# A graph attention layer on one core: x's first two tiles on two DMA queues, and W_sa's rest moved to the last passes of two tiles

## The chip, the cores and the metric

The kernel runs on one core of one Trainium2 chip. The metric is the device time of one execution in microseconds (us); lower is better. A core has five engines with a queue of instructions each: PE (matrix multiplication, with its weight loads shown apart as PEld), DVE (vector), ACT (scalar), POOL (GpSimd) and SP (which here only issues DMAs). Engines wait for each other on semaphores. Data lie in SBUF, matrix products in the banks of PSUM, and DMA engines bring data from the chip's memory.

## What is computed

x has 2048 rows (nodes) of 256, adj is a 2048 x 2048 matrix of zeros and ones, stored in bfloat16; the reference calls the layer with adj for both of its adjacency inputs. Cut to what matters:

```python
attn_a = sigmoid(concatenate([adj @ x, x], axis=1) @ Wa.T + ba)
attn_b = sigmoid(concatenate([adj @ x, x], axis=1) @ Wb.T + bb)
h = x @ W_sa
s_left, s_right = h @ a_sa[0, :256], h @ a_sa[0, 256:]
scores = s_left[:, None] + s_right[None, :]
e = where(adj != 0, exp(-leaky_relu(scores, 0.01)), 0.0)
attn = e / (sum(e, axis=1, keepdims=True) + 1e-05)
x_a = attn @ h
x_b = adj @ (x @ W_gcnb) + b_gcnb
x = layernorm(x + sigmoid(attn_a * x_a + attn_b * x_b))
```

## The kernel before

The nodes are 16 tiles of 128 rows. The kernel has a head (the first part, in which x is turned and multiplied by the weights) and a long main part, in which PE multiplies the adjacency blocks and the attention blocks with what the head has made. The change is in the head alone.

**Split operands.** A 32-bit operand is split into a rounded upper part ("hi") and a rest ("lo"), so that three passes (hi x hi, hi x lo, lo x hi) give a product with nearly the full 32 bits. `w_hi` and `w_lo` are the parts of the weights `w_raw`, `xT_hi` and `xT_lo` (names `e_hi` and `e_lo` in the profile, whose memory they share) those of the turned x. A pass of one tile is two matrix instructions, one for each half of the 256 features.

**A tile's way through the head.** `transpose_x(t)` turns tile t on PE (L321, two instructions, into a bank `tr`); ACT rounds it (L509), DVE makes its rest (`split_x`, L661). `project_g(t)` multiplies it by W_gcnb and the gates' columns (three passes: `leading_g`, `multiply_lo`, `rest_g`; L362 for passes with `w_hi`, L369 for the pass with `w_lo`), and `project_e(t)` by W_sa and two score columns. Then `take_y` and `scale_node`, `take_h` copy the results out on ACT (L522, L513, L518) and DVE (L673 to L674, L666 to L667) into `y` and `h`.

**The first four tiles** (`HEAD` = 4) are written out by hand, in PE's order: 14 matrix instructions on zeros (`keep_busy(WARM[0])`, L374), `transpose_x(0)`, two more on zeros, the gates' rows turned (L382), `transpose_x(1)`, one more on zeros, the leading passes of g for tiles 0 and 1, their `w_lo` passes, `transpose_x(2)` and `(3)`, and so on until the four `project_e`. The banks `tr[2]` and `tr[3]` take the turned tiles 2 and 3, then the products e of tiles 0 and 1, then the turned tiles 6 and 7; `transpose_x(7)` therefore waits until `take_h(1)` on DVE is done:

```python
if HEAD + 2 <= t < HEAD + 4:
    pe.wait_ge(h_lo_ready, t - HEAD - 1)
```

**Where the weights' rests come from.** POOL makes W_gcnb's rest (L283) and then W_sa's (L288). The score columns of `w_raw` are four products of W_sa with `a_spread` (a_sa copied to every partition; it lies in `expo`), which DVE makes (`multiply_a`, L702); DVE also splits these columns (L715 makes the upper part, L717 the rest). POOL starts L288 after the last of the four products.

**The loads.** SP issues, in this order: x's first pair of tiles, the rows of the gates, a_sa, x's second pair, then the other pairs, each waiting for the pair two before it. ACT issues W_gcnb and then W_sa.

Of the kernel before, what the change touches and what calls it, by code (L numbers as in the profile page):

```python
# [17 lines left out]
def gnn_layer(nc, x, adj, W_sa, a_sa, W_gcnb, b_gcnb, Wa, ba, Wb, bb, out):  # L18
# [13 lines left out]
    FIRST = PRO  # L32
    HEAD = 4
    LAST = TILES - 1
    WARM = (14, 2, 1)
    PAIRS = TILES // 2


# [18 lines left out]
    with ExitStack() as ctx:  # L57
# [60 lines left out]
        a_in = sem("a_in")  # L118
        biases_in = sem("biases_in")
        x_loaded = [sem(f"x_loaded{i}") for i in range(PAIRS)]  # L120
        adj_loaded = [sem(f"adj_loaded{i}") for i in range(ADJ_IN)]
        turned = [sem(f"turned{i}") for i in range(ADJ_TURNED)]
        stored = [sem(f"stored{i}") for i in range(ROWS)]
# [91 lines left out]
        @block.sync  # L215
        def _(sp):

            nc.sync.dma_start(x_in[:, 0], x_pairs[0]).then_inc(x_loaded[0], 16)
            nc.sync.dma_start(gate_rows[0:2 * KC, :],
                              Wa.rearrange("o (c p) -> (o c) p", p=P)).then_inc(gate_rows_in, 16)  # L220
            nc.sync.dma_start(gate_rows[2 * KC:4 * KC, :],
                              Wb.rearrange("o (c p) -> (o c) p", p=P)).then_inc(gate_rows_in, 16)
            nc.sync.dma_start(a_spread, a_sa.partition_broadcast(P)).then_inc(a_in, 16)
            for n in range(1, PAIRS):
                if n >= 2:
                    sp.wait_ge(x_loaded[n - 2], LOADED)
                nc.sync.dma_start(x_in[:, n], x_pairs[n]).then_inc(x_loaded[n], 16)
            nc.sync.dma_start(bias_row[:], b_gcnb.partition_broadcast(P)).then_inc(biases_in, 16)
            nc.sync.dma_start(gate_bias[:, 0:1], ba.partition_broadcast(P)).then_inc(biases_in, 16)
            nc.sync.dma_start(gate_bias[:, 1:2], bb.partition_broadcast(P)).then_inc(biases_in, 16)  # L230

            def turn_adj(t):
                sp.wait_ge(adj_loaded[t % ADJ_IN], LOADED * (t // ADJ_IN + 1))
                if t >= ADJ_TURNED:
                    for parity in range(2):
                        sp.wait_ge(adjT_ready[parity], QPT // 2 * (t - ADJ_TURNED + 1))
                nc.sync.dma_start_transpose(adj_turned[:, t % ADJ_TURNED],
                                            adj_in[:, t % ADJ_IN]).then_inc(turned[t % ADJ_TURNED], 16)

            def store_row(t):  # L240
                sp.wait_ge(out_ready, t + 1)
                nc.sync.dma_start(out_rows[t], row[:, t % ROWS]).then_inc(stored[t % ROWS], 16)

            for t in range(2 * ADJ_TURNED):
                turn_adj(t)
            for t in range(TILES):
                store_row(t)
                if t + 2 * ADJ_TURNED < TILES:
                    turn_adj(t + 2 * ADJ_TURNED)
            for s in range(ROWS):  # L250
                sp.wait_ge(stored[s], LOADED * (TILES // ROWS))
# [57 lines left out]
        def _(pe):  # L309

            def transpose_x(t):
                if t % 2 == 0:
                    pe.wait_ge(x_loaded[t // 2], LOADED)
                if t >= PRO:
                    pe.wait_ge(xT_lo_ready, t - PRO + 1)
                if HEAD + 2 <= t < HEAD + 4:
                    pe.wait_ge(h_lo_ready, t - HEAD - 1)
                if t == SPREAD_AT + 5:
                    pe.wait_ge(sl_spread, 1)
                for k in range(KC):  # L320
                    last = nc.tensor.transpose(tr[t % PRO][:, k * P:(k + 1) * P],  # L321
                                               x_in[:, t // 2, t % 2, k * P:(k + 1) * P], ident[:])
                last.then_inc(xT_tr, 1)
# [14 lines left out]

            def rest_g(t):
                pe.wait_ge(xT_lo_ready, t + 1)  # L340
                multiply_hi(bank_g(t), xT_lo, t, C_G, G_COLS, False).then_inc(proj_g_done, 1)

            def project_e(t):
                if t < 2:
                    pe.wait_ge(xT_lo_ready, t + 3)
                elif t < HEAD:
                    pe.wait_ge(y_lo_ready, t - 1)
                else:
                    pe.wait_ge(h_lo_ready, t - 1)
                if t == 0:  # L350
                    pe.wait_ge(w_sa_hi, 1)
                    pe.wait_ge(small_hi, 2)
                multiply_hi(bank_e(t), xT_hi, t, 0, E_COLS, True)
                if t == 0:
                    pe.wait_ge(w_sa_lo, 1)
                    pe.wait_ge(score_w_lo, 1)
                multiply_lo(bank_e(t), t, 0, E_COLS)
                multiply_hi(bank_e(t), xT_lo, t, 0, E_COLS, False).then_inc(proj_e_done, 1)

            def multiply_hi(ps, xt, t, col, cols, first):  # L360
                for k in range(KC):
                    last = nc.tensor.matmul(ps[:, 0:cols], xt[:, t % PRO, k * P:(k + 1) * P],  # L362
                                            w_hi[:, k, col:col + cols], start=(first and k == 0),
                                            stop=(not first and k == KC - 1))
                return last

            def multiply_lo(ps, t, col, cols):
                for k in range(KC):
                    nc.tensor.matmul(ps[:, 0:cols], xT_hi[:, t % PRO, k * P:(k + 1) * P], w_lo[:, k, col:col + cols],  # L369
                                     start=False, stop=False)  # L370

            def keep_busy(count):
                for _ in range(count):
# [6 lines left out]
            keep_busy(WARM[1])  # L380
            pe.wait_ge(gate_rows_in, 2 * LOADED)
            nc.tensor.transpose(tr[3][:, 0:4 * KC], gate_rows[:], ident[0:4 * KC, 0:4 * KC]).then_inc(gate_cols_tr, 1)  # L382
            transpose_x(1)
            keep_busy(WARM[2])
            leading_g(0)
            leading_g(1)
            pe.wait_ge(gate_w_lo, 1)
# [11 lines left out]
                rest_g(t)  # L399
            transpose_x(4)  # L400
            transpose_x(5)
            for t in range(HEAD):
                project_e(t)

            def spread_sl(grp):
# [97 lines left out]
        def _(act):  # L503
# [25 lines left out]
            def node_tile(t):  # L529
# [10 lines left out]
                if t > SPREAD_AT:  # L540
                    first_exponential(t - SPREAD_AT - 1)

            nc.scalar.dma_start(w_raw[:, :, C_G:C_G + D],
                                W_gcnb.rearrange("(k p) d -> p k d", p=P)).then_inc(w_gcnb_in, 16)
            nc.scalar.dma_start(w_raw[:, :, 0:D], W_sa.rearrange("(k p) d -> p k d", p=P)).then_inc(w_sa_in, 16)
            split_x(0)
            split_x(1)
# [103 lines left out]
        def _(dve):  # L651
# [57 lines left out]
            for k in range(KC):  # L709
                for side in range(2):  # L710
                    multiply_a(k, side)
            for t in range(2, HEAD):
                split_x(t)
            dve.wait_ge(score_w, 2 * KC)
            nc.vector.tensor_copy(w_hi[:, :, C_LR:C_LR + 2], w_raw[:, :, C_LR:C_LR + 2]).then_inc(small_hi, 1)  # L715
            dve.wait_ge(small_hi, 2)
            nc.vector.tensor_tensor(w_lo[:, :, C_LR:C_LR + 2], w_raw[:, :, C_LR:C_LR + 2],  # L717
                                    w_hi[:, :, C_LR:C_LR + 2].bitcast(F32), ALU.subtract).then_inc(score_w_lo, 1)
            for t in range(HEAD):
                take_y(t)  # L720
            take_h(0)
# [186 lines left out]
```

## Time and profile before

| | us |
|---|---|
| device time, median of 3 runs | 193.82 |
| lowest and highest of the 3 | 193.46 and 193.86 |
| the profiled execution, device time | 193.32 |
| its span, first to last instruction of the program | 191.5 |
| PE busy in that span | 184.6 |

The profile is of one execution. The span is what its trace shows; the device time holds 1.8 us more, which lie around the span. The profiled execution was 0.5 us below the median of the runs. PE is busy for 96% of the span, and the main part begins some 30 us after the start.

### The profile page before, as it was taken

The page shows a single profiled execution, that of the slowest core. Times are in us where ns is not written, and L with a number is a line of the kernel's source. Part 1 is how long each engine was busy: PE and PEld are TensorE (multiplying, and loading weights), DVE is VectorE, ACT ScalarE, POOL GpSimd, SP SyncE. Part 2 cuts the span into 40 slices and gives each one's busy share as a digit, 9 for nine tenths or more (in the row PEclk, how much of TensorE's full clock was granted, in tenths as well). Part 3 has the DMA queues.
Part 4 walks back from the last instruction along what each step waited for, and adds up shares of the span by engine and source line. Part 5 has one row for each costly group of instructions (what it writes and reads, how often), then busy time and mean ns, then how long its engine had stood idle before and what let it go on. Part 6 is the DMA issues. An engine that isn't in the chain of part 4 may idle for free.

```text
span 191.5 us, 4363 instructions
## 1 busy us (share of the span) xinstructions
PE 184.6 (96%) x1527; PEld 183.7 (96%) x1527; DVE 160.4 (84%) x460; ACT 141.3 (74%) x337; POOL 53.3 (28%) x75
## 2 busy tenths in 40 slices
PE   7999999999999999999999999999999999999980
PEld 7899999999999999999999999999999999999970
DVE  0898899799999999888898888888888989897653
ACT  2578989999978988787878787788787878642320
POOL 1530011011260614333333333333313131323131
PEclk9999999999999999999999999999999999999997
DMA  6779899999999795959697968575905000000100
GB/s 177 238 153 240 180 207 158 63 183 145 216 193 205 159 181 108 178 91 142 108 123 128 118 134 154 97 153 98 153 27 113 27 0 27 5 27 0 33 27 27
DMA packets 41398, 22.97 MB, mean 120 GB/s; under 512 B 34312, under 2 KB 39072, under 8 KB 41376
## 3 DMA queue, kind: packets, MB, share of 16 engines
q1 hardware_dynamic: 38352, 12.99, 35.7%
q0 software_dynamic: 2480, 9.18, 29.5%
q10 hardware_dynamic: 544, 0.52, 0.8%
q8 instruction: 12, 0.20, 0.4%
q14 instruction: 10, 0.08, 0.1%
HBM read 20.58 MB, written 2.11 MB: 118 GB/s over the span
## 4 chain that ended last, share of the span: by engine, by line
PE 96%; DVE 1%; POOLq 0%; issue 0%; ACT 0%; POOL 0%
PE acc_e L463 16%; PE acc_g L439 16%; PE acc_e L456 16%; PE acc_e L458 15%; PE acc_g L442 15%; PE acc_e L362 4%; PE acc_g L362 4%; PE acc_e L369 2%; PE tr L321 2%; PE acc_g L374 2%; PE acc_g L369 2%; PE tr L471 1%; PE acc_g L437 1%; PE tr L362 1%; POOLq L57 0%; DVE row L875 0%
## 5 line engine op out<-in xcount | busy, mean ns | idle before, releaser
L439 PE MATMUL acc_g<-y,adjT 128*128 128x260 f32 x256 | 64.3, 283 | 0.0
L456 PE MATMUL acc_e<-h,e_hi 128*128 128x258 f32 x256 | 62.3, 281 | 0.0
L458 PE MATMUL acc_e<-h,e_hi 128*128 128x256 f32 x240 | 60.0, 282 | 0.0
L442 PE MATMUL acc_g<-y,adjT 128*128 128x256 f32 x240 | 59.5, 280 | 0.0
L587 ACT CAST e_hi<-e_full 128x512 fp32r<-128x512 f32 x64 | 39.7, 620 | 26.5 <-PE acc_e L463 25.1
L569 ACT ACTIVATE expo<-sl_row,score_n 128x256 f32<-128x256 f32 x112 | 50.5, 499 | 0.1
L756 DVE TENSOR_TENSOR e_lo<-e_full,e_hi 128x512 fp32r<-128x512 f32 x64 | 44.0, 688 | 7.3 <-ACT e_hi L587 7.0
L439 PEld LDWEIGHTS acc_g<-y,adjT 128*128 128x128 f32 x256 | 48.2, 188 | 0.0
L456 PEld LDWEIGHTS acc_e<-h,e_hi 128*128 128x128 f32 x256 | 47.7, 190 | 0.0
L442 PEld LDWEIGHTS acc_g<-y,adjT 128*128 128x128 f32 x240 | 45.4, 189 | 0.0
L458 PEld LDWEIGHTS acc_e<-h,e_hi 128*128 128x128 f32 x240 | 45.1, 188 | 0.0
L736 DVE SCALAR_TENSOR_TENSOR e_full<-adjT,expo 128x512 f32<-128x512 f32 x64 | 43.9, 687 | 0.4 <-issue 0.2
L463 PE MATMUL acc_e<-h,e_lo 128*128 128x258 f32 x256 | 41.1, 282 | 0.0
L463 PEld LDWEIGHTS acc_e<-h,e_lo 128*128 128x128 f32 x256 | 35.2, 189 | 0.0
L270 POOL TENSOR_TENSOR rstd<-moments,norm_consts 128x1 f32<-128x1 f32 x16 | 3.0, 187 | 90.4 <-DVE moments L819 90.4
L279 POOL TENSOR_SCALAR row<-row,moments,rstd 128x256 f32<-128x256 f32 x15 | 22.2, 1480 | 1.6
L580 ACT CAST adjT<-adj_turned 128x512 fp32r<-128x512 bf16 x32 | 19.4, 606 | 0.2 <-PE acc_g L442 0.2
L266 POOL DMA_DIRECT2D adj_in<-in_adj_dram x16 | 9.8, 612 | 30.3 <-DMA adj_turned<-adj_in 29.7
L273 POOL TENSOR_TENSOR rstd<-rstd,norm_consts 128x1 f32<-128x1 f32 x16 | 14.4, 901 | 1.3
L748 DVE CAST adjT<-adj_turned 128x512 fp32r<-128x512 bf16 x32 | 13.5, 421 | 0.0
L606 ACT ACTIVATE row<-row 128x256 f32<-128x256 f32 x16 | 6.5, 405 | 4.3 <-DVE row L875 2.9
L806 DVE SCALAR_TENSOR_TENSOR row<-acc_e,gates,row 128x256 f32<-128x256 f32 x16 | 7.7, 484 | 1.8
(96 smaller groups left out, 221.3 us busy)
## 6 DMA issues: line engine op xcount, KB each, us to landing
adj_in<-in_adj_dram POOLq DMA_DIRECT2D x16, 512.0 KB, 6.5
x_in<-in_x_dram SPq DMA_DIRECT2D x8, 256.0 KB, 4.1
out_dram<-row SPq DMA_DIRECT2D x16, 128.0 KB, 1.7
sl_row<-sl_dram POOLq DMA_DIRECT2D x1, 768.0 KB, 5.1
w_raw<-in_L_gnn_W_gcnb_dram ACTq DMA_DIRECT2D x1, 256.0 KB, 3.9
w_raw<-in_L_gnn_W_sa_dram ACTq DMA_DIRECT2D x1, 256.0 KB, 4.1
expo<-in_L_gnn_a_sa_dram SPq DMA_DIRECT2D x1, 256.0 KB, 4.3
adj_turned<-adj_in SPq DMA_TRANSPOSE x16, 5.7
```

Source lines behind the costliest of these rows:

```text
L279: nc.gpsimd.tensor_scalar(row[:, t % ROWS], row[:, t % ROWS], moments[:, t % ROWS, 0:1], rstd[:, t % 2], ALU.subtract, ALU.mult).then_inc( ...
L362: last = nc.tensor.matmul(ps[:, 0:cols], xt[:, t % PRO, k * P:(k + 1) * P], w_hi[:, k, col:col + cols], start=(first and k == 0), stop=(no ...
L439: last = nc.tensor.matmul(ps_g[:, 0:D + 4], blk, y[:, j, HI_PASS_G], start=(j == 0), stop=(j == TILES - 1))
L442: last = nc.tensor.matmul(ps_g[:, FEAT], blk, y[:, j, LO_PASS], start=False, stop=False, skip_group_check=True)
L456: nc.tensor.matmul(ps_e[:, 0:D + 2], blk, h[:, j, HI_PASS_E], start=(j == 0), stop=False)
L458: nc.tensor.matmul(ps_e[:, FEAT], blk, h[:, j, LO_PASS], start=False, stop=False, skip_group_check=True)
L463: last = nc.tensor.matmul(ps_e[:, 0:D + 2], e_lo[:, n % E, b * P:(b + 1) * P], h[:, j, HI_PASS_E], start=False, stop=(j == TILES - 1))
L569: last = nc.scalar.activation(expo[:, grp % 2, j], sl_row[:, GT * P * grp:GT * P * (grp + 1)], ACT.Exp, bias=score_n99[:, j, 1:2])
L580: nc.scalar.copy(adjT[:, n % ADJ_T].rearrange("p (b i) -> p b i", b=QB), adj_turned[:, tile % ADJ_TURNED, q * QB:(q + 1) * QB]).then_inc(a ...
L587: nc.scalar.copy(e_hi[:, n % E], e_full[:, n % FULL]).then_inc(e_hi_ready, 1)
L736: nc.vector.scalar_tensor_tensor(out=e_full[:, n % FULL].rearrange("p (b i) -> p b i", b=QB), in0=adjT[:, n % ADJ_T].bitcast(F32).rearrang ...
L756: nc.vector.tensor_tensor(e_lo[:, n % E], e_full[:, n % FULL], e_hi[:, n % E].bitcast(F32), ALU.subtract).then_inc(e_lo_ready, 1)
```

## The change

The change loads x's first two tiles apart, tile 0 on SP's queue and tile 1 on ACT's, between W_gcnb and W_sa, with a semaphore of its own; x's second pair still follows a_sa on SP's queue. It takes 3 of the 14 instructions on zeros away and puts the one on zeros that stood behind `transpose_x(1)` ahead of it. It moves the pass with `w_lo` to the end of `project_e`, for tiles 0 and 1 behind the other passes of both. On DVE it moves the split of the score columns ahead of the splits of tiles 2 and 3.

```diff
-    WARM = (14, 2, 1)
+    WARM = (11, 2, 1)
...
-            nc.sync.dma_start(x_in[:, 0], x_pairs[0]).then_inc(x_loaded[0], 16)
+            nc.sync.dma_start(x_in[:, 0, 0], x[0:P]).then_inc(x_loaded[0], 16)
...
             nc.sync.dma_start(a_spread, a_sa.partition_broadcast(P)).then_inc(a_in, 16)
-            for n in range(1, PAIRS):
-                if n >= 2:
-                    sp.wait_ge(x_loaded[n - 2], LOADED)
+            nc.sync.dma_start(x_in[:, 1], x_pairs[1]).then_inc(x_loaded[1], 16)
+            for n in range(2, PAIRS):
+                sp.wait_ge(x_loaded[n - 2], LOADED)
                 nc.sync.dma_start(x_in[:, n], x_pairs[n]).then_inc(x_loaded[n], 16)
...
+                if t == 1:
+                    pe.wait_ge(x_second_in, LOADED)
...
                 multiply_hi(bank_e(t), xT_hi, t, 0, E_COLS, True)
+                multiply_hi(bank_e(t), xT_lo, t, 0, E_COLS, False)
+                if t >= 2:
+                    rest_e(t)
+
+            def rest_e(t):
                 if t == 0:
                     pe.wait_ge(w_sa_lo, 1)
                     pe.wait_ge(score_w_lo, 1)
-                multiply_lo(bank_e(t), t, 0, E_COLS)
-                multiply_hi(bank_e(t), xT_lo, t, 0, E_COLS, False).then_inc(proj_e_done, 1)
+                multiply_lo(bank_e(t), t, 0, E_COLS, True).then_inc(proj_e_done, 1)
...
+            keep_busy(WARM[2])
             transpose_x(1)
-            keep_busy(WARM[2])
...
-            for t in range(HEAD):
+
+            for t in range(2):
+                project_e(t)
+            for t in range(2):
+                rest_e(t)
+            for t in range(2, HEAD):
                 project_e(t)
...
                                 W_gcnb.rearrange("(k p) d -> p k d", p=P)).then_inc(w_gcnb_in, 16)
+
+            nc.scalar.dma_start(x_in[:, 0, 1], x[P:2 * P]).then_inc(x_second_in, 16)
             nc.scalar.dma_start(w_raw[:, :, 0:D], W_sa.rearrange("(k p) d -> p k d", p=P)).then_inc(w_sa_in, 16)
...
-            for t in range(2, HEAD):
-                split_x(t)
             dve.wait_ge(score_w, 2 * KC)
...
+            for t in range(2, HEAD):
+                split_x(t)
```

The left out lines hand the flag that ends a bank's group of passes to the pass that is now the last.

On DVE, from the last product of the score columns (ISA, L702 before and L717 in the change) on, the order before is:

```order
L702 ISA e_full,w_raw<-w_raw,expo 128x256
L702 ISA w_raw 128x1
L661 TENSOR_TENSOR e_lo<-tr,e_hi 128x256 [waits xT_hi_ready] x2
L715 CAST w_hi<-w_raw 128x2x2 [waits score_w]
L717 TENSOR_TENSOR w_lo<-w_raw,w_hi 128x2x2 [waits small_hi]
L673 COPY small_g<-acc_e 128x4 [waits y_hi_ready]
```

and in the change:

```order
L717 ISA e_full,w_raw<-w_raw,expo 128x256
L717 ISA w_raw 128x1
L728 CAST w_hi<-w_raw 128x2x2 [waits score_w]
L730 TENSOR_TENSOR w_lo<-w_raw,w_hi 128x2x2 [waits small_hi]
L676 TENSOR_TENSOR e_lo<-tr,e_hi 128x256 [waits xT_hi_ready] x2
L688 COPY small_g<-acc_e 128x4 [waits y_hi_ready]
```

The two splits of tiles 2 and 3 (L661, L676 in the change) have gone behind the two instructions on the score columns.

On PE, where e of tiles 0 and 1 is made (bank `tr`; `w_hi,e_lo` is the pass with x's rest, `w_lo,e_hi` the pass with the weights' rest), the order before is:

```order
L362 MATMUL tr<-w_hi,e_hi 128x258 [waits small_hi,w_sa_hi,xT_lo_ready]
L362 MATMUL tr<-w_hi,e_hi 128x258
L369 MATMUL tr<-w_lo,e_hi 128x258 [waits score_w_lo,w_sa_lo]
L369 MATMUL tr<-w_lo,e_hi 128x258
L362 MATMUL tr<-w_hi,e_lo 128x258 x2
L362 MATMUL tr<-w_hi,e_hi 128x258 [waits xT_lo_ready]
L362 MATMUL tr<-w_hi,e_hi 128x258
L369 MATMUL tr<-w_lo,e_hi 128x258 x2
L362 MATMUL tr<-w_hi,e_lo 128x258 x2
```

and in the change:

```order
L369 MATMUL tr<-w_hi,e_hi 128x258 [waits small_hi,w_sa_hi,xT_lo_ready]
L369 MATMUL tr<-w_hi,e_hi 128x258
L369 MATMUL tr<-w_hi,e_lo 128x258 x2
L369 MATMUL tr<-w_hi,e_hi 128x258 [waits xT_lo_ready]
L369 MATMUL tr<-w_hi,e_hi 128x258
L369 MATMUL tr<-w_hi,e_lo 128x258 x2
L376 MATMUL tr<-w_lo,e_hi 128x258 [waits score_w_lo,w_sa_lo]
L376 MATMUL tr<-w_lo,e_hi 128x258 x3
```

Tile 0's last instruction was the sixth of these twelve and is now the tenth; tile 1's is the twelfth in both.

## Rows read from the trace of the kernel before

**Rows 1.** The page's chain that ended last: share of the span by engine.

```profile
PE 96%; DVE 1%; POOLq 0%; issue 0%; ACT 0%; POOL 0%
```

**Rows 2.** Timeline of PE in the head: start us, us, engine, line, operation.

```profile
1.17 3.36 PE L374 MATMUL acc_g<-e_hi 128*128 128x256 f32 x14 [1.17 <-DVE e_hi L688]
...
5.75 0.99 PE L362 MATMUL acc_e<-w_hi,e_hi 128*128 128x260 f32 x4
6.66 0.72 PE L369 MATMUL acc_e<-w_lo,e_hi 128*128 128x260 f32 x4
7.22 0.60 PE L321 MATMUL tr<-ident,x_in 128*128 128x128 f32 x4
...
9.13 0.64 PE L362 MATMUL acc_g<-w_hi,e_lo 128*128 128x260 f32 x4
...
9.96 0.48 PE L362 MATMUL tr<-w_hi,e_hi 128*128 128x258 f32 x2
...
10.53 0.40 PE L362 MATMUL tr<-w_hi,e_lo 128*128 128x258 f32 x2
...
12.97 0.65 PE L321 MATMUL tr<-ident,x_in 128*128 128x128 f32 x4
```

**Rows 3.** Timeline of SP: issues of a_sa (L223) and x's second pair (L227).

```profile
1.98 0.36 SPq L223 DMA_DIRECT2D expo<-in_L_gnn_a_sa_dram  x1
2.38 0.43 SPq L227 DMA_DIRECT2D x_in<-in_x_dram  x1
```

**Rows 4.** The page's DMA issues: count, KB each, us to landing.

```profile
expo<-in_L_gnn_a_sa_dram SPq DMA_DIRECT2D x1, 256.0 KB, 4.3
```

**Rows 5.** Line L227, only the issue at 2.38 (x's second pair).

```profile
DMA to landing us min/median/max: 4.6/4.6/4.6
```

**Rows 6.** Stretches: busy time by engine; last PEclk, DMA share and GB/s.

```profile
3.30:4.20 0.90, 0.90 (x6) 0.90 (x5) 0.00 (x0) 0.00 (x0) 0.00 (x0) 1.00 1.09 381
7.00:8.00 1.00, 1.00 (x11) 1.00 (x10) 1.00 (x6) 0.36 (x2) 0.00 (x0) 1.00 0.06 22
```

**Rows 7.** Timeline of DVE and POOL in the head.

```profile
4.65 0.43 DVE L692 CAST w_hi<-w_raw 128x512 fp32r<-128x512 f32 x1 [3.53 <-DMA w_raw<-in_L_gnn_W_gcnb_dram]
...
5.24 1.28 POOL L283 TENSOR_TENSOR w_lo<-w_raw,w_hi 128x512 fp32r<-128x512 f32 x1 [3.69 <-DVE w_hi L692]
...
5.72 0.92 DVE L661 TENSOR_TENSOR e_lo<-tr,e_hi 128x256 fp32r<-128x256 f32 x2
...
6.55 0.41 DVE L702 CUSTOM_DVE_ANT_0 e_full<-w_raw,expo 128x256 f32<-128x256 f32 x1
...
7.92 0.09 DVE L702 DVE_READ_ACCUMULATOR2_ANT w_raw<- 128x1 f32 x1
...
8.05 0.76 DVE L661 TENSOR_TENSOR e_lo<-tr,e_hi 128x256 fp32r<-128x256 f32 x2
...
8.16 1.29 POOL L288 TENSOR_TENSOR w_lo<-w_raw,w_hi 128x512 fp32r<-128x512 f32 x1 [1.64 <-DVE w_raw L702]
...
8.72 0.76 DVE L715 CAST w_hi<-w_raw 128x4 fp32r<-128x4 f32 x1
...
9.51 0.17 DVE L717 TENSOR_TENSOR w_lo<-w_raw,w_hi 128x4 fp32r<-128x4 f32 x1
```

**Rows 8.** Line L273 (POOL): duration ns min/median/max, first and last start us.

```profile
L273 POOL TENSOR_TENSOR rstd<-rstd,norm_consts x16: 560/948/960, 54.3 to 188.3; 128x1 f32<-128x1 f32 x16
```

**Rows 9.** Line L773 (DVE), the same columns.

```profile
L773 DVE TENSOR_SCALAR gates<-gates x16: 147/195/370, 47.8 to 182.7; 128x2 f32<-128x2 f32 x16
```

**Rows 10.** Timeline of POOL and DVE near the end.

```profile
181.76 0.56 POOL L273 TENSOR_TENSOR rstd<-rstd,norm_consts 128x1 f32<-128x1 f32 x1
...
182.42 1.23 POOL L279 TENSOR_SCALAR row<-row,moments,rstd 128x256 f32<-128x256 f32 x1
...
182.66 0.33 DVE L773 TENSOR_SCALAR gates<-gates 128x2 f32<-128x2 f32 x1 [0.27 <-ACT gates L592]
```

**Rows 11.** Timeline of ACT and DVE: first steps of taking h of tiles 0 and 1.

```profile
10.97 0.17 ACT L513 ACTIVATE node_scale<-tr 128x1 f32<-128x1 f32 x1 [0.75 <-PE tr L362]
...
12.01 0.47 ACT L518 ACTIVATE h<-tr,node_scale 128x256 fp32r<-128x256 f32 x1
...
12.59 0.47 DVE L667 SCALAR_TENSOR_TENSOR h<-tr,node_scale,h 128x256 fp32r<-128x256 f32 x1
```

More of the change, by code:

```diff
@@ L120, in gnn_layer @@
         x_loaded = [sem(f"x_loaded{i}") for i in range(PAIRS)]
+        x_second_in = sem("x_second_in")
         adj_loaded = [sem(f"adj_loaded{i}") for i in range(ADJ_IN)]
@@ L340, in rest_g @@
                 pe.wait_ge(xT_lo_ready, t + 1)
-                multiply_hi(bank_g(t), xT_lo, t, C_G, G_COLS, False).then_inc(proj_g_done, 1)
+                multiply_hi(bank_g(t), xT_lo, t, C_G, G_COLS, False, True).then_inc(proj_g_done, 1)
             def project_e(t):
@@ L356, in project_e, with multiply_hi @@
                     pe.wait_ge(score_w_lo, 1)
-                multiply_lo(bank_e(t), t, 0, E_COLS)
-                multiply_hi(bank_e(t), xT_lo, t, 0, E_COLS, False).then_inc(proj_e_done, 1)
-            def multiply_hi(ps, xt, t, col, cols, first):
+                multiply_lo(bank_e(t), t, 0, E_COLS, True).then_inc(proj_e_done, 1)
+            def multiply_hi(ps, xt, t, col, cols, first, end=False):
                 for k in range(KC):
@@ L363, in multiply_hi, with multiply_lo @@
                                             w_hi[:, k, col:col + cols], start=(first and k == 0),
-                                            stop=(not first and k == KC - 1))
+                                            stop=(end and k == KC - 1))
                 return last
-            def multiply_lo(ps, t, col, cols):
+            def multiply_lo(ps, t, col, cols, end=False):
                 for k in range(KC):
-                    nc.tensor.matmul(ps[:, 0:cols], xT_hi[:, t % PRO, k * P:(k + 1) * P], w_lo[:, k, col:col + cols],
-                                     start=False, stop=False)
+                    last = nc.tensor.matmul(ps[:, 0:cols], xT_hi[:, t % PRO, k * P:(k + 1) * P],
+                                            w_lo[:, k, col:col + cols], start=False, stop=(end and k == KC - 1))
+                return last
             def keep_busy(count):
```

## The prediction

> **What bounds the kernel now.** I read the chain of waits first: PE holds 96% of it [rows 1]. From some point in the head on, PE never stops, so the end moves by as much as PE's dense stretch is moved or interrupted. The timeline of PE shows where that stretch begins [rows 2]. Until 5.75 PE runs on zeros or waits. The passes with W_gcnb's rest start at 6.66, the transposes of tiles 2 and 3 follow at 7.22, the passes with the rests of tiles 2 and 3 at 9.13 (two instructions each, 0.12 apart), e of tile 0 at 9.96, the transposes of tiles 6 and 7 at 12.97.
>
> What releases 6.66 is in the timeline of DVE and POOL [rows 7]: W_gcnb lands, DVE rounds it at 4.65 (0.43), POOL makes its rest from 5.24 to 6.52. Two other things come close to PE in this stretch. x's second pair is issued at 2.38 and lands 4.6 later, at 6.98 [rows 3, 5], 0.24 ahead of its use at 7.22. And h of tile 1: ACT's work on the products begins at 10.97, as soon as tile 0's last pass (10.53, 0.40) is out, and runs through to DVE's instruction at 12.59, which ends at 13.06 [rows 2, 11]. PE starts the transposes at 12.97; those of tile 7, two instructions later (0.11 each, so 13.19), may only start behind 13.06 and the way from DVE to PE, which I put at 0.1 to 0.15 (POOL starts at 8.16, 0.15 behind DVE's result at 8.01 [rows 7]). That wait has next to no slack.
>
> **The change, step by step.** All sums are against the profiled execution, 193.32, which is 0.50 under the median of the runs, 193.82.
>
> *Fillers.* Three of fourteen instructions on zeros go: 14 take 3.36 [rows 2], so 0.24 each, 0.72 together. They lie ahead of the first tile's landing and cost or give nothing by themselves; what replaces them is a wait for tile 0, or nothing if it lands by 3.8.
>
> *The first loads.* Tile 0 alone is 128 KB, so W_gcnb has 128 KB less ahead of it. At the 381 GB/s of the stretch from 3.3 to 4.2 [rows 6] that is 0.34, so the passes at 6.66 could come at about 6.3. Tile 1's part now lies behind W_gcnb on ACT's queue, and its way (transposes, ACT's rounding, the leading pass) is about as long as POOL's, so I count no more. But next on PE stand tiles 2 and 3. In front of their pair the same bytes have to come as before (x's two tiles, both weights, a_sa), through a DMA side that is full until 7 (381 GB/s at 3.3 to 4.2, then 22 from 7.0 on [rows 6]). So the pair lands at 6.98 as before, and PE can start it at about 7.08 instead of 7.22: a gain of 0.14. Bounds: nothing if the pair is 0.14 later; 0.6 if it lands early enough to follow the passes directly.
>
> The Trainium skill (DMA: Bandwidth & Descriptors, "Issuing engines are not separate DMA queues") says that DMAs from different engines end up on the same 16 DMA engines, and that a second issuer only saves issue time. By that alone the gain here would be nothing instead of 0.14.
>
> *W_sa issued one DMA later, a_sa.* ACT issues one DMA more (the two issues on SP stand 0.4 apart [rows 3]); its first work is only due behind tile 0's transposes, so this is hidden. a_sa landed at 6.28 (1.98 + 4.3 [rows 3, 4]), and DVE's products began at 6.55, right behind the splits of tiles 0 and 1 (5.72 to 6.64 [rows 7]). If those come earlier, a_sa's landing decides: products from about 6.4, so the last at 7.86 instead of 8.01, a gain of 0.15. Bounds: 0 and 0.5 (if a_sa no longer counts).
>
> *The score columns' split ahead of tiles 2 and 3.* Its own time is two instructions of 0.17 (L717 [rows 7]; L715's 0.76 is treated next). Unhindered, the splits of tiles 2 and 3 would run from 8.2 to 9.0, where they now end at 8.81; PE needs the first at 9.13, so this costs nothing, with 0.2 to spare. But at just that moment POOL starts L288, 0.15 behind the last product, and holds on for 1.29. The trace shows twice what DVE and POOL do to each other there. L715 started in the middle of L288 (8.72) and took 0.76, until 9.48, just behind L288's end at 9.45 [rows 7], for four elements. And POOL's L273 takes 0.56 where DVE is idle or at small work (181.76 [rows 10]) and 0.95 in the median [rows 8], where DVE's big instructions with two operands in SBUF run. In the new order L728 (was L715) starts some 0.1 ahead of POOL and gets through; L730 (was L717) has to wait for its result, so it comes behind POOL's start, with two operands in SBUF. I take it that it is held as L715 was, until POOL's end. Then: last product 7.86, POOL from 8.01 (a little later behind L728) to 9.35, L730 out at 9.5, and, as the next instruction overlaps it by 0.09, splits of tiles 2 and 3 from 9.42 to 10.18. PE's third rest pass (tile 3's) needs the second of them: 10.18 + 0.14 = 10.32 instead of 9.13 + 0.24 = 9.37. That is **0.95** later, and the 0.14 of the first loads is swallowed in it. Behind the held DVE stand the splits, then `take_y`; ACT's y is not late, so nothing else is added. Bounds: 0 if L730 is not held, 1.1 if the products come no earlier.
>
> For this the Trainium skill (SBUF — State Buffer, "Who interferes with whom") has the rule: a DVE instruction with two SBUF inputs contends with a GpSimd instruction that reads SBUF, and whoever is first has the shared ports for its whole instruction. A row differs on "whole": near the end L773 started 0.24 into POOL's 1.23, took 0.33 instead of its shortest 0.15, and was out at 182.99, long before POOL's end at 183.65 [rows 9, 10]. By the rule the term is the 0.95 above; by L773's row L730 would be out some 0.6 behind POOL's start, at 8.6, tile 3's split at 9.4, and the term would be 0.15. L715 is the nearer row, since it met the same POOL instruction.
>
> *W_sa's rest at the end.* Tile 0's e is finished with the tenth instead of the sixth instruction: 4 x 0.12 = 0.49 later, counted from the start of e. ACT's first step (10.97) follows by 0.49, and with it the whole row of ACT and DVE steps to 13.06, since ACT is in order and stood idle for 0.75 ahead of 10.97 [rows 11]. PE's transposes of tile 7 had no slack, so PE stands still for about 0.5 there: **0.50**. Below: 0.4, if some 0.1 of slack hides behind my lag of 0.1 to 0.15; nothing excludes it. The rest in itself (POOL's L288 out at 9.45, used at about 10.3) had slack before, so moving it back gives nothing. Behind 13 the order of passes changes too, but PE does not wait there.
>
> Sum: 0.95 + 0.50 = 1.45, 193.32 + 1.45 = 194.77 on the profiled execution, 195.27 on the median. I forecast 195.0, between the two.
>
> **The rivals.** A change within 0.2% (0.39 us) can't be told from none.
> (a) L730 slips through, or is held only as long as L773 was. Then only the small head gain and the e passes count: -0.14 + 0.50 = +0.36, 193.7 to 194.2; with 0.15 for a short hold, 193.9 to 194.4. For it: L773's row, and that it has only four elements to read. Against: L715's row.
> (b) The other side, not slower: x's second pair lands by 6.5, since the early bytes flow better on two queues, and L730 isn't held. PE then gains up to 0.6 at 7.22 and gives back 0.5 at tile 7: 193.2 on the profiled execution, 193.7 on the median, no change. It turns to faster only if the pair lets PE start 0.9 earlier, or the wait at tile 7 hides. Against it: the DMA side was full.
> (c) The two queues bring nothing earlier: +0.50 without the hold, 193.8 to 194.3.
> (d) PE's clock. The fillers step by 0.24 for 256 columns, later matmuls by 0.12 for 260 [rows 2], the two levels of 1.2 and 2.4 GHz, while the records give a granted clock of 1.00 all along [rows 6]. With fewer fillers PE waits more ahead of 5.75; if the rise comes later, instructions take 0.24 instead of 0.12 until it comes: +0.5 for the four passes at 6.66, partly covered by the wait for x's second pair, and +0.5 for the four transposes behind them. I take +0.5 on top of (a): 194.2 to 194.7.
>
> **How the numbers follow.** Held to POOL's end: 0.45. (a) 0.30, of it a short hold 0.12. (b) 0.12. (c) 0.07. (d) without a hold 0.06. The likeliest gives 195.0. Slower by over 0.2%: the hold, half of (a) and of (c), (d), together 0.70; within: the other halves and half of (b), 0.24; faster: the other half of (b), 0.06. The range: below, 193.6 takes in (a), (c) and half of (b); above, 195.5 takes in the hold with products no earlier and the e passes at 0.50.
>
> **What would show it.** Right: L730 much longer than 0.17, ending with POOL's L289; a PE wait ahead of the rest passes of tiles 2 and 3, released by DVE's split; ACT's first step of h 1.5 (not 1.0) behind the first e pass; a PE wait of about half a microsecond ahead of tile 7's transposes. Wrong: L730 at 0.17, or x's second pair well ahead of 6.9 with PE's transposes right behind the passes.

## The result and the profile after

| | before | after |
|---|---|---|
| device time, median of 5 runs each, us | 193.80 | 195.80 |
| lowest and highest, us | 193.46 and 193.86 | 195.49 and 195.86 |
| the profiled execution, device time, us | 193.32 | 195.86 |
| its span, us | 191.5 | 194.0 |

The ratio is 1.0108, with a 95% interval of 1.0097 to 1.0119: slower by 2.1 us (1.9 to 2.3), against a forecast of 195.0 and an upper bound of 195.5. The direction was right and the size too small. A few executions took over 1.5% longer than the fastest of their kernel; ranges and counts of executions below leave them out. A difference in us is the ratio less one, times 193.5, since the kernel before had medians of 193.5 to 193.7 in the sets of runs that follow.

The timeline of PE in the changed kernel, to be held against [rows 2] (start us, us, engine, line, operation; L369 and L376 were L362 and L369, L324 was L321):

```profile
1.18 2.71 PE L382 MATMUL acc_g<-e_hi 128*128 128x256 f32 x11 [1.18 <-DVE e_hi L703]
3.69 0.63 PE L324 MATMUL tr<-ident,x_in 128*128 128x128 f32 x2
...
5.54 1.61 PE L369 MATMUL acc_e<-w_hi,e_hi 128*128 128x260 f32 x4
6.94 1.07 PE L376 MATMUL acc_e<-w_lo,e_hi 128*128 128x260 f32 x4
8.05 1.12 PE L324 MATMUL tr<-ident,x_in 128*128 128x128 f32 x4
8.82 1.22 PE L369 MATMUL acc_e<-w_hi,e_lo 128*128 128x260 f32 x4
...
10.70 0.43 PE L369 MATMUL acc_g<-w_hi,e_hi 128*128 128x260 f32 x2
...
11.21 0.64 PE L369 MATMUL acc_g<-w_hi,e_lo 128*128 128x260 f32 x4
...
12.04 0.49 PE L369 MATMUL tr<-w_hi,e_hi 128*128 128x258 f32 x2
...
15.04 0.38 PE L324 MATMUL tr<-ident,x_in 128*128 128x128 f32 x2
15.79 0.41 PE L324 MATMUL tr<-ident,x_in 128*128 128x128 f32 x2 [0.36 <-DVE h L682]
```

The first pass of e moved from 9.96 to 12.04, by 2.08, and tile 7's transposes stand 0.75 behind those of tile 6, where one step of a pair is 0.22: another 0.53. Together 2.6, and the span is 2.5 longer. So the whole loss lies ahead of 16 us, in two places, as predicted; the first of them is 2.08 and not 0.95. Four equal matrix instructions take 1.22 at 8.82 and 0.64 at 11.21: until about 10.7 PE steps by 0.21 (260 columns each, so its level of 1.2 GHz), and from there on by 0.12. Before, the four at 6.66 took 0.72 and those at 9.13 0.64 [rows 2].

DVE and POOL in the same stretch, against [rows 7] (L728 and L730 split the score columns, L289 is POOL's rest of W_sa, L676 makes the splits of tiles 2 and 3):

```profile
7.62 0.42 DVE L717 CUSTOM_DVE_ANT_0 e_full<-w_raw,expo 128x256 f32<-128x256 f32 x1 [0.87 <-DMA w_raw<-in_L_gnn_W_sa_dram]
...
9.12 0.17 DVE L728 CAST w_hi<-w_raw 128x4 fp32r<-128x4 f32 x1
9.23 1.27 POOL L289 TENSOR_TENSOR w_lo<-w_raw,w_hi 128x512 fp32r<-128x512 f32 x1 [3.16 <-DVE w_raw L717]
9.33 1.20 DVE L730 TENSOR_TENSOR w_lo<-w_raw,w_hi 128x4 fp32r<-128x4 f32 x1
10.45 0.74 DVE L676 TENSOR_TENSOR e_lo<-tr,e_hi 128x256 fp32r<-128x256 f32 x2
```

L728 gets through 0.1 ahead of POOL; L730 takes 1.20 instead of 0.17 and ends at 10.53, with POOL at 10.50. That is the predicted hold. But all of it lies 1.0 to 1.2 later than predicted: the four products begin at 7.62, not 6.4, and what released them is W_sa.

The page's DMA issues of the changed kernel (count, KB each, us to landing), against [rows 4]:

```profile
w_raw<-in_L_gnn_W_sa_dram ACTq DMA_DIRECT2D x1, 256.0 KB, 5.9
expo<-in_L_gnn_a_sa_dram SPq DMA_DIRECT2D x1, 256.0 KB, 5.2
```

W_sa was issued at 1.7 and landed at 7.6. x's second pair (L225) landed 5.7 behind its issue at 2.3, at 8.0, where it landed at 6.98 before [rows 3, 5].

Two things therefore stand at 11.2 at once. PE at half speed gets there at 11.21 with no wait in front; and had PE been fast, the splits, out at 11.19, would have kept tile 3's pass until 11.33. One profile can't say which of them is the loss.

### The profile page after: what moved, and what is told of

Read it like the earlier page. It is cut to its first block, busy times and chain, and to the rows that moved or that the text cites. A ratio compares the mean times of both kernels' runs of the same rounds, so it can differ in the third digit from the quotient of the medians.

```text
span 194.0 us, 4358 instructions
## 1 busy us (share of the span) xinstructions
PE 186.8 (96%) x1524; PEld 185.5 (96%) x1524; DVE 161.0 (83%) x460; ACT 141.8 (73%) x337; POOL 53.3 (27%) x75
## 4 chain that ended last, share of the span: by engine, by line
PE 95%; DVE 2%; ACT 1%; issue 0%; POOLq 0%; POOL 0%
PE acc_e L476 16%; PE acc_g L452 16%; PE acc_e L469 16%; PE acc_e L471 15%; PE acc_g L455 15%; PE acc_e L369 4%; PE acc_g L369 4%; PE tr L324 2%; PE acc_e L376 2%; PE acc_g L382 2%; PE acc_g L376 2%; PE tr L484 1%; PE acc_g L450 1%; PE tr L369 1%; DVE h L682 0%
```

## The experiments

Three theories. **H**: the held split is the loss ahead of e, made longer by whatever delays the products. **C**: PE's late rise to 2.4 GHz is, and the fillers taken away are its cause. **D**: the first loads are, because W_sa, a_sa and the second pair land later.

### Each part alone, in the kernel before

`e2_score_split`: only the split's place on DVE.

```diff
-            for t in range(2, HEAD):
-                split_x(t)
             dve.wait_ge(score_w, 2 * KC)
...
+            for t in range(2, HEAD):
+                split_x(t)
```

> The kernel before with the score columns' split ahead of the splits of tiles 2 and 3, nothing else. Theory H: the products end at 8.01 as before, the split with two SBUF inputs takes about 1.2 instead of 0.17 and is out with POOL at 9.45, the splits of tiles 2 and 3 end at 10.3, the rest pass of tile 3 comes at 10.45 instead of 9.37: +1.1, 194.7 to 194.9. No wait at tile 7 (e is as before). If the hold only covers what PE's clock costs anyway: within 0.3 of before.

Measured: 194.21 to 194.83, ratio 1.0049 (1.0031 to 1.0066), +0.95 us. Its timeline (the split's rest is L715 here):

```profile
8.68 1.28 POOL L288 TENSOR_TENSOR w_lo<-w_raw,w_hi 128x512 fp32r<-128x512 f32 x1 [2.23 <-DVE w_raw L702]
8.77 1.20 DVE L715 TENSOR_TENSOR w_lo<-w_raw,w_hi 128x4 fp32r<-128x4 f32 x1
10.36 0.84 PE L362 MATMUL acc_g<-w_hi,e_lo 128*128 128x260 f32 x4 [0.68 <-DVE e_lo L661]
```

The hold and its price are the prediction's: PE waits for DVE's split ahead of the rest passes.

`e3_rest_last`: only the order of e's passes, the part of the change's diff that puts `rest_e` behind the other passes.

```diff
-                multiply_lo(bank_e(t), t, 0, E_COLS)
-                multiply_hi(bank_e(t), xT_lo, t, 0, E_COLS, False).then_inc(proj_e_done, 1)
+                multiply_lo(bank_e(t), t, 0, E_COLS, True).then_inc(proj_e_done, 1)
```

> The kernel before with W_sa's rest in the last passes of tiles 0 and 1, nothing else. The term of the prediction: tile 0's e is out with the tenth matmul instead of the sixth, 0.49 later, ACT's first step of h at 11.46 instead of 10.97, PE stands still for 0.4 to 0.5 ahead of tile 7's transposes: 194.2 to 194.3. If the wait at tile 7 comes from the late head and not from the order of the passes: 193.6 to 193.8.

Measured: 193.75 to 194.44, ratio 1.0028 (1.0015 to 1.0041), +0.54 us. In its timeline PE starts e at 10.08, ACT its first step of h 1.50 later (1.01 in [rows 2, 11]), and tile 7 waits:

```profile
11.58 0.17 ACT L523 ACTIVATE node_scale<-tr 128x1 f32<-128x1 f32 x1 [1.24 <-PE tr L373]
...
13.08 0.38 PE L321 MATMUL tr<-ident,x_in 128*128 128x128 f32 x2
13.82 0.41 PE L321 MATMUL tr<-ident,x_in 128*128 128x128 f32 x2 [0.36 <-DVE h L677]
```

`e4_loads`: only the loads (with the last filler ahead of tile 1), 14 fillers.

```diff
-            nc.sync.dma_start(x_in[:, 0], x_pairs[0]).then_inc(x_loaded[0], 16)
+            nc.sync.dma_start(x_in[:, 0, 0], x[0:P]).then_inc(x_loaded[0], 16)
...
+            nc.scalar.dma_start(x_in[:, 0, 1], x[P:2 * P]).then_inc(x_second_in, 16)
```

> The kernel before with the new loads (x's tile 1 on ACT's queue ahead of W_sa, the last filler ahead of tile 1's transposes), 14 fillers, old order on DVE, W_sa's rest in the middle. Theory D: W_sa lands 4.9 to 5.9 behind its issue instead of 4.1, at 6.6 to 7.6 instead of 5.33, so ACT's rounding and DVE's products (6.55 before) begin at 7.0 to 7.6 and the splits of tiles 2 and 3 behind them are 0.4 to 1.1 later; x's second pair lands at 7.2 to 8.0 instead of 6.98. That is 0.4 to 1.0 at the rest passes of tiles 2 and 3: 194.2 to 194.8. The prediction's term for the loads (a gain of 0.14): 193.6 to 193.8.

Measured: 193.70 to 194.25, ratio 1.0018 (1.0008 to 1.0027), +0.35 us, where the prediction had a gain. Its page and timeline:

```profile
w_raw<-in_L_gnn_W_sa_dram ACTq DMA_DIRECT2D x1, 256.0 KB, 5.3
```

```profile
4.14 0.43 DVE L697 CAST w_hi<-w_raw 128x512 fp32r<-128x512 f32 x1 [3.02 <-DMA w_raw<-in_L_gnn_W_gcnb_dram]
...
6.54 0.51 PE L365 MATMUL acc_e<-w_hi,e_hi 128*128 128x260 f32 x2 [0.17 <-ACT e_hi L512]
6.88 0.64 PE L372 MATMUL acc_e<-w_lo,e_hi 128*128 128x260 f32 x4
7.68 0.66 PE L324 MATMUL tr<-ident,x_in 128*128 128x128 f32 x4 [0.16 <-DMA x_in<-in_x_dram]
...
9.63 0.64 PE L365 MATMUL acc_g<-w_hi,e_lo 128*128 128x260 f32 x4
```

W_gcnb lands earlier (its rounding starts at 4.14 instead of 4.65), but the passes with its rest come at 6.88 instead of 6.66: they stand behind tile 1's leading pass, which waits for ACT. Then the second pair is late too, landing 5.3 behind its issue instead of 4.6. The price lies between the expectation's two cases, below theory D's, and its place is not the one that D named: the rest passes at 9.63 start without a wait, so with the old order on DVE the late products cost nothing here.

`e1_fillers`: only `WARM = (11, 2, 1)`.

> The kernel before with 11 fillers instead of 14, nothing else. Theory C (fewer fillers make PE's rise to 2.4 GHz late): x's first pair lands at 4.33 as before, so PE stands idle from about 3.7 to 4.4; the rise comes behind 6, at worst at about 10.7, and PE's passes from 6.66 on step by 0.21 instead of 0.12; at worst about +2.1, 195.9, and in most executions over 194.3. If fillers are nothing (the first loads and the hold are the whole loss): 193.6 to 193.8.

Measured: two groups, four executions at 193.28 to 193.42 and seven at 194.66 to 195.55; ratio 1.0046 (1.0020 to 1.0072). The profiled one was of the first group (its passes at 6.79 run at 0.12), so it doesn't show what the second had; the dose of the next run does.

`e10_fillers_8`: `WARM = (8, 2, 1)` in the kernel before.

> The kernel before with 8 fillers, nothing else (11 gave two groups of times, 193.3 to 193.4 and 194.7 to 195.6). Theory C: with PE idle from about 3.05 to 4.4 the early rise is rarer still; most or all times lie at 194.7 to 195.8, and the trace shows the rise far behind 5.4 and passes from 6.66 on at 0.21 instead of 0.12. If the two groups have nothing to do with the fillers: times as before, 193.3 to 193.8, with some strays.

Measured: all of six at 194.50 to 195.56, ratio 1.0076 (1.0057 to 1.0096). Timeline:

```profile
4.46 0.66 PE L321 MATMUL tr<-ident,x_in 128*128 128x128 f32 x2 [1.21 <-DMA x_in<-in_x_dram]
...
7.43 1.07 PE L369 MATMUL acc_e<-w_lo,e_hi 128*128 128x260 f32 x4
8.30 1.06 PE L321 MATMUL tr<-ident,x_in 128*128 128x128 f32 x4
9.01 1.22 PE L362 MATMUL acc_e<-w_hi,e_lo 128*128 128x260 f32 x4
10.02 0.47 PE L362 MATMUL acc_g<-w_hi,e_hi 128*128 128x260 f32 x2
```

PE idles for 1.21 ahead of tile 0 and then runs at 1.2 GHz until about 10.1, with 1.07 and 1.22 for four instructions that took 0.72 [rows 2] and 0.73 before (this line is of the kernel before):

```profile
7.58 0.73 PE L362 MATMUL acc_e<-w_hi,e_lo 128*128 128x260 f32 x4
```

So the fillers are not nothing: the fewer there are, the more executions are late. With 14 it was none of the 24 of the kernel before that ran beside `e1_fillers`, with 11 seven of eleven, with 8 six of six. That is read from the times; of the late ones one was profiled.

`e12_loads_11`: the loads and 11 fillers together, the first part of the change as it was made.

> The kernel before with the new loads and 11 fillers, the old split and order of passes: the first part of the change as it was made. Theory C: tile 0 is there when the fillers end, so PE isn't idle at 3.7, but it is thinly used from 3.9 to 5.5; times spread from 193.6 (early rise: passes at 6.2, x's second pair at 7.5 to 8.0) to 195.5 (rise at about 10.7), the median over 194.2. Without the clock: 193.6 to 194.0, as with 14 fillers (193.89).

Measured: spread from 193.30 to 195.94 over ten executions, ratio 1.0042 (1.0017 to 1.0068). The best is no better than the best of before.

### Two parts together, and parts undone

`e8_old_loads`: the changed kernel with the loads and 14 fillers of before, that is, the split's place and the order of e's passes together.

> The changed kernel with the loads and fillers of before: only the split's new place and W_sa's rest last are left. By the prediction's two terms: products out at 8.01 as before, the split held by POOL until 9.45, splits of tiles 2 and 3 until about 10.3, rest passes 1.1 later than before, and 0.5 at tile 7: 195.4. If the loads and the clock are the cause of the whole first stall and the hold is nothing: 0.5 alone, 194.3. W_sa lands at 5.33 and the clock rises at 4.76 as before in both.

Measured: 194.63 to 195.99, ratio 1.0077 (1.0059 to 1.0095), +1.49 us. The prediction's sum for these two parts was 1.45. The profiled execution took the longest of the six, 195.99: PE stepped by 0.21 until about 10.7 there as well, with 14 fillers, as its passes with W_gcnb's rest show:

```profile
7.55 1.07 PE L373 MATMUL acc_e<-w_lo,e_hi 128*128 128x260 f32 x4
```

So 14 make an early rise likely and don't ensure it, and the 1.49 holds a late rise in at least one of the six.

`e5_after_14`, `e6_after_old_split` and `e7_after_14_old_split`: the changed kernel with 14 fillers again, with the split behind tiles 2 and 3 again, and with both.

> The changed kernel with 14 fillers again, all else as changed. Theory C (the clock is the cause: with 11 fillers PE's level of 2.4 GHz comes at 10.74 instead of 4.76, and PE at half speed is what is late at the rest passes of tiles 2 and 3): the rise comes back to about 4.8, PE goes through the head at steps of 0.12, starts the transposes at x's second pair (8.06) and the rest passes 1.91 behind it, at 9.97 instead of 11.21: 194.5. Theory H (the held split is as late as PE): the rise comes back too, but the splits of tiles 2 and 3 end at 10.8 and 11.2 as before, so the third rest pass stands at about 11.3 instead of 11.45: 195.6 to 195.7, next to no gain. Theory D (late loads alone; fillers are nothing): 195.8, with no change at any place behind 5.5.

> The changed kernel with the score columns' split behind the splits of tiles 2 and 3 again, 11 fillers. The split with two SBUF inputs no longer stands ahead of the splits, which run from about 9.1 to 9.9. Theory C: PE is at 1.2 GHz until about 10.7 and gets to the rest passes at 11.2 whether DVE is ready or not: 195.7 to 195.8, no gain. Theory H alone: the rest passes come at about 10.1 and the time is 194.6 to 194.8.

> Both at once: 14 fillers and the old place of the score columns' split, new loads and W_sa's rest last kept. If the clock and the held split are two covers of the same stretch (each alone takes little away), then both together give what neither gives alone: transposes of tiles 2 and 3 at x's pair (about 8.06), rest passes at 9.97 instead of 11.21: -1.24, 194.5. What is left over 193.8 is 0.5 at tile 7 and the late pair. If late loads are the whole cause: still 195.8. If the clock alone is: the same as with 14 fillers alone.

| | lowest to highest (n) | ratio |
|---|---|---|
| 14 fillers | 195.12 to 195.89 (5) | 1.0096 (1.0081 to 1.0111) |
| old split | 193.78 to 196.22 (6) | 1.0063 (1.0032 to 1.0094) |
| both | 193.97 to 196.05 (11) | 1.0062 (1.0041 to 1.0083) |

With 14 fillers PE was fast from about 5.7 in the profiled execution (195.12), and lost the time all the same: its rest passes stand at 10.28, released by DVE's split, which L730 held until 9.89.

```profile
8.69 1.20 DVE L730 TENSOR_TENSOR w_lo<-w_raw,w_hi 128x4 fp32r<-128x4 f32 x1
...
10.28 0.84 PE L369 MATMUL acc_g<-w_hi,e_lo 128*128 128x260 f32 x4 [0.71 <-DVE e_lo L676]
```

With the old split the times lie over 2.4 us apart, and in the profiled one, at 194.29, PE was fast and waited 0.83 for x's second pair:

```profile
7.71 0.66 PE L324 MATMUL tr<-ident,x_in 128*128 128x128 f32 x4 [0.83 <-DMA x_in<-in_x_dram]
```

Theory C alone falls with the first of these, H alone with the second's 196.22. I had expected both together to do clearly better than the split alone; they did not.

### The causes one by one

`e11_pool_waits`: `e2_score_split`, but POOL starts W_sa's rest only behind the split.

```diff
-            pool.wait_ge(score_w, 2 * KC)
+            pool.wait_ge(score_w_lo, 1)
```

> The score columns' split ahead of the splits of tiles 2 and 3 in the kernel before (194.71 by itself), but POOL starts W_sa's rest only when that split is out. Theory H (POOL's instruction holds the split): the split takes 0.17 instead of 1.20, the splits of tiles 2 and 3 run from about 8.5 to 9.2 beside POOL's rest, the rest pass of tile 3 comes at 9.4 as before, POOL's rest is out at about 9.9 to 10.1 and used at 10.3: 193.5 to 193.8, the whole 1.17 gone. If the split is slow for a reason of its own: 194.5 to 194.9, no gain.

Measured: 193.27 to 193.80 over twelve, ratio 1.0003 (0.9993 to 1.0013). Timeline:

```profile
8.80 0.17 DVE L715 TENSOR_TENSOR w_lo<-w_raw,w_hi 128x4 fp32r<-128x4 f32 x1
9.12 1.30 POOL L288 TENSOR_TENSOR w_lo<-w_raw,w_hi 128x512 fp32r<-128x512 f32 x1 [2.60 <-DVE w_lo L715]
9.59 0.64 PE L362 MATMUL acc_g<-w_hi,e_lo 128*128 128x260 f32 x4
```

The same instruction takes 0.17 once POOL isn't there, and the 0.95 is gone: POOL's instruction is the cause of the hold, shown.

`e9_w_sa_first`: the changed kernel with ACT's second and third load exchanged.

```diff
+            nc.scalar.dma_start(w_raw[:, :, 0:D], W_sa.rearrange("(k p) d -> p k d", p=P)).then_inc(w_sa_in, 16)
             nc.scalar.dma_start(x_in[:, 0, 1], x[P:2 * P]).then_inc(x_second_in, 16)
-            nc.scalar.dma_start(w_raw[:, :, 0:D], W_sa.rearrange("(k p) d -> p k d", p=P)).then_inc(w_sa_in, 16)
```

> The changed kernel with W_sa ahead of x's tile 1 on ACT's queue, nothing else. If W_sa is late because 128 KB more stand in front of it on its own queue: it lands 4.0 to 4.4 behind its issue (5.2 to 5.6) instead of 4.9 to 5.9 behind it (6.6 to 7.6), and DVE's products no longer wait for it but for a_sa or the split of tile 1. If the two queues disturb each other whatever their order, W_sa lands as late as in the changed kernel. The time: the products, POOL's rest and the held split come 0 to 0.6 earlier, tile 1 a little later; 195.3 to 195.8, since PE's clock can cover it.

Measured: 195.06 to 196.76, ratio 1.0146 (1.0117 to 1.0175), slower still and five of the six above the range expected. The page's issues, PE's timeline, and two stretches (busy time by engine; behind them PEclk, DMA share, GB/s):

```profile
w_raw<-in_L_gnn_W_sa_dram ACTq DMA_DIRECT2D x1, 256.0 KB, 3.7
...
x_in<-in_x_dram ACTq DMA_DIRECT2D x1, 128.0 KB, 4.9
```

```profile
6.67 0.44 PE L324 MATMUL tr<-ident,x_in 128*128 128x128 f32 x2 [1.41 <-DMA x_in<-in_x_dram]
```

```profile
8.20:10.70 2.50, 2.50 (x13) 2.50 (x13) 2.43 (x10) 1.28 (x4) 1.21 (x1) 0.50 0.64 210
...
11.60:14.00 2.40, 2.40 (x22) 2.40 (x22) 1.55 (x7) 0.65 (x2) 0.97 (x2) 1.00 0.94 231
```

W_sa lands early as soon as tile 1 isn't in front of it, and tile 1 lands 4.9 behind its issue instead of 3.4: what is late is what stands last on ACT's queue. PE then idles 1.41 for tile 1, and here the records show the fall: a granted clock of 0.50 with 13 matrix instructions in 2.5 us, then 1.00 with 22 in 2.4. In the other traces the records begin with the rise, and the view gives 1.00 ahead of it; there the steps alone tell.

`e13_after_pool_waits` and `e14_after_14_pool_waits`: the changed kernel with the edit of `e11_pool_waits`, at 11 and at 14 fillers.

> The changed kernel with POOL's rest of W_sa waiting for the score columns' split, 11 fillers. If the hold sets the stall: the split takes 0.17, the splits of tiles 2 and 3 come 1.0 earlier, and all executions gain about 0.9: 194.6 to 195.0. If PE's late clock sets it: executions with the rise at about 10.7 stay at 195.3 to 195.8, those with an early rise go down to about 194.0 to 194.6, and the times spread over more than 1 where the changed kernel's lay within 0.4.

> The same with 14 fillers. If both count and fillers help the rise: median below that of the run with 11 fillers, at 194.1 to 194.6 (0.5 for tile 7, 0.3 for the loads), against 195.33 with 14 fillers and the hold. If the fillers are nothing: as with 11.

Measured with 11: 193.80 to 194.44 in seven executions, 195.01 to 196.18 in five, ratio 1.0058 (1.0035 to 1.0081). With 14: 193.75 to 194.72 in ten and 195.97 in one, ratio 1.0050 (1.0032 to 1.0068). This answers the question that one profile could not: with the hold gone at its cause, executions come down by about 1.4 where PE isn't late, and stay at 195 to 196 in the rest. The profiled one (193.80) is of the first group:

```profile
8.43 0.16 DVE L730 TENSOR_TENSOR w_lo<-w_raw,w_hi 128x4 fp32r<-128x4 f32 x1
...
9.19 0.64 PE L369 MATMUL acc_g<-w_hi,e_lo 128*128 128x260 f32 x4
...
13.76 0.41 PE L324 MATMUL tr<-ident,x_in 128*128 128x128 f32 x2 [0.36 <-DVE h L682]
```

Only the half microsecond at tile 7 is left of the loss. The profiled execution with 14 fillers (194.67) lost time at another place: PE was fast from about 4 us and then stood still until x's second pair landed, 5.7 behind its issue.

```profile
8.05 0.66 PE L324 MATMUL tr<-ident,x_in 128*128 128x128 f32 x4 [1.05 <-DMA x_in<-in_x_dram]
```

The median with 14 fillers is no lower than with 11, against what I expected; what differs is how many executions are late, and one in eleven against five in twelve is too few to tell 14 from 11 by. That the five of the second group had a late rise is argued from the two groups and from the traces of `e10_fillers_8` and of the changed kernel; none of those five was profiled.

`e15_pair_first` and `e16_loads_pair_first`: x's second pair ahead of a_sa, in the kernel before and with the new loads at 14 fillers.

```diff
+            nc.sync.dma_start(x_in[:, 1], x_pairs[1]).then_inc(x_loaded[1], 16)
             nc.sync.dma_start(a_spread, a_sa.partition_broadcast(P)).then_inc(a_in, 16)
-            for n in range(1, PAIRS):
-                if n >= 2:
-                    sp.wait_ge(x_loaded[n - 2], LOADED)
+            for n in range(2, PAIRS):
+                sp.wait_ge(x_loaded[n - 2], LOADED)
```

> The kernel before with x's second pair ahead of a_sa on SP's queue, nothing else. The pair lands at about 6.3 instead of 6.98 and a_sa at about 7.0 instead of 6.28. PE could start the transposes of tiles 2 and 3 right behind the passes at 7.14 instead of 7.22, but the products wait for a_sa, from 7.1 instead of 6.55, so the splits of tiles 2 and 3 behind them are out at 9.3 instead of 8.8 and the rest passes 0.1 to 0.3 later: 193.5 to 193.9. If the pair bounds the head more than the products do: 193.2 to 193.4.

> Two queues with 14 fillers as in the run of the loads alone (193.89), x's second pair ahead of a_sa. If a_sa in front of the pair is what makes the loads cost 0.34: the pair lands by 7.0 instead of 7.5 and the time is 193.5 to 193.7. If W_sa's late landing and the products behind it are: a_sa lands later still, the splits of tiles 2 and 3 end at 9.6 to 9.9, and the time is 193.9 to 194.2.

Measured: 193.39 to 193.97 with one at 195.55, ratio 1.0009 (0.9990 to 1.0028); and 193.47 to 194.29, ratio 1.0012 (1.0002 to 1.0021), against 1.0018 with a_sa in front, which can't be told apart. In the second the wait for the pair is gone and the products wait for a_sa instead, until 7.33. No version beat the kernel before.

## Why the prediction was wrong

**The steps that failed are the first loads and the fillers**, a term with a small gain and a term put at nothing.

**The first loads.** I wrote that the pair "lands at 6.98 as before" and took a gain of 0.14; a_sa was to decide the products, with the last at 7.86, and W_sa's place behind tile 1 was costed as one more issue, "hidden". W_sa landed 4.0 to 4.2 behind its issue in the eight traces with the old loads, and 4.7 to 5.9 in the nine with tile 1 in front of it, where the products began at 6.73 to 7.62 instead of 6.4. The second pair, behind a_sa, landed 4.4 to 4.7 behind its issue in seven traces with the old loads and 4.8 to 5.7 in eight with the new ones. The loads alone cost 0.35 (0.15 to 0.52). I counted bytes over all queues and not what stands in front of what on one queue. That goes for W_sa, as `e9_w_sa_first` shows; it doesn't explain the pair, which has 128 KB less ahead of it on SP's queue than before, and why that landed later stays open. No case of the range had the loads lose: rival (c) let them bring nothing, and the upper bound of 195.5 took in "products no earlier", not later. Besides, the profile that the sums start from was an early one: its products began at 6.55, those of the seven other traces with the old loads at 6.77 to 7.27.

**Fillers.** That they "cost or give nothing by themselves" was wrong: 11 of them cost 0.9 (0.4 to 1.4) on the mean in the kernel before, nothing in some executions and 1.1 to 2.0 in others. The rival on PE's clock had the mechanism at a chance of 0.06 and too low a price. In the changed kernel as a whole they cost little more, since the hold covers the same stretch: 1.0108 with 11 and 1.0096 with 14, intervals that overlap. Each filler is also shorter than the 0.24 of the sum: 14 took 3.36 and 11 took 2.71, so 0.22.

**The score columns' split**: right in mechanism and place, and in size with some luck. 0.95 was predicted and 0.95 measured alone (0.60 to 1.28), but the 0.95 counted on products 0.15 earlier, which the kernel before doesn't have; the bound without them was 1.1, and the interval holds both. The instruction took 1.20 in the five traces where it started 0.1 behind POOL's, and 0.16 or 0.17 in the three where POOL waited for it. The rule of the Trainium skill (SBUF — State Buffer, "Who interferes with whom"), that the first of the two has the ports for its whole instruction, agrees with L730's 1.20, and rival (a), from L773's row, fell. L773 was a far row: it has one input in SBUF (`gates<-gates`), L730 has two (`w_lo<-w_raw,w_hi`). L715 has one as well and was held, so why L773 was out early stays open. Of the signs that were named, the PE wait released by DVE's split is not in the changed kernel's own trace, where PE itself was late; it is in those of `e2_score_split` and `e5_after_14`.

**W_sa's rest last**: right. 0.50 predicted, 0.54 measured alone (0.29 to 0.79), 0.53 in the changed kernel's own trace, with the signs that were named for it.

**The sum.** These two parts gave 1.49 together (1.14 to 1.84) against 1.45. What is missing is the other two: 2.09 less 1.49 is 0.60, give or take 0.4, for loads and fillers, where I had a gain that the hold was to swallow. How the 0.60 divides inside the change is not shown: 14 fillers again gave back 0.23, which can't be told from nothing, and the changed kernel with the old loads and 11 fillers was not tried. Besides, the sum on the median was 195.27 and I forecast 195.0, below it, for no row's sake. Rivals (b) and (c) fell with the loads and the hold.

**The rule on queues** (Trainium skill, DMA: Bandwidth & Descriptors, "Issuing engines are not separate DMA queues") gave no gain by a second issuer. The runs agree that the time gained none (best of `e12_loads_11` 193.30, best of before beside it 193.18). W_gcnb, with 128 KB less ahead of it, did come earlier, its rounding at 4.14 to 4.30 instead of 4.57 to 4.76, but the loads that landed later cost more than that gave.

## What to carry to other kernels

Moving a load to another engine's queue is no free choice of a free queue: list what then stands behind it there, look up when each of those is due, and see in a trace when it lands. Where PE works on zeros to be fast in time, take such instructions away only with the spread of many executions in hand, since a profile of one lucky execution shows no loss (`e1_fillers`). And where a stall has two causes of the same length, undoing either shows little; take each away at its cause, and read the groups of times, not the mean alone.

## What the runs showed of the hardware

PE's rise to 2.4 GHz came anywhere from about 4 us (`e6_after_old_split`, whose two instructions on zeros at 3.97 took 0.53, not 0.78 as in the changed kernel) to about 10.7 (the changed kernel) in kernels whose PE work of the first 3 us is alike. The program alone doesn't decide it: `e3_rest_last` and `e8_old_loads` have the same work on PE and differ on DVE alone, behind 8 us. The passes with W_gcnb's rest took 1.07 in the profiled execution of the second, shown above, and in that of the first:

```profile
6.86 0.64 PE L373 MATMUL acc_e<-w_lo,e_hi 128*128 128x260 f32 x4
```

The Trainium skill (TensorE: Matmul & The Clock Gate, "What you observe") says that the point varies by some half a microsecond from run to run; here it is several. What decides it was not tried.

The order of two loads on ACT's queue moved their landing without more bytes in all: W_sa took 3.7 us ahead of tile 1 (`e9_w_sa_first`) and 4.7 to 5.9 behind it. Why it varies so much in one order stays open.
